# A DLRM tower: eight tables looked up by one-hot products instead of nine, the products moved in four stores and four loads, and the first layers of the MLP placed in the second tile

### What is the reference?

```python
e = stack([tbl_f[ids[:, f]] for f in range(26)], axis=1)          # 2048 x 26 x 128
combined = concatenate([dense[:, None, :], e], axis=1)             # 2048 x 27 x 128
interactions = einsum('bnd,bmd->bnm', combined, combined)
z = concatenate([dense, interactions[:, TRIU_I, TRIU_J]], axis=1)  # 128 + 351
h = concatenate([z, dense], axis=1)                                # 607
h = maximum(h @ W_top1 + b_top1, 0)                                # 512
h = maximum(h @ W_top2 + b_top2, 0)                                # 256
y = h @ W_top3                                                     # 1
```

### Which lines change?

Table 7 is gathered, so that eight tables are looked up by one-hots and eighteen vectors are gathered; the ring of one-hots has 20 places instead of 11. In a unit after the first the lookups 0 to 4 stand before each of the first tile's turns, the pairs of the unit before are split after the first tile's dots, and the layers of the MLP stand between the second tile's turns. The scratch has the products of one pair in one row. So a unit is stored in four transfers, one for each quadrant of 32 partitions, and loaded in four instead of thirteen. The last tile's four stores and four loads are shared between the SyncE, ScalarE and GpSimd queues. The weights' loads wait for the last table.

```diff
@@ -23,7 +23,7 @@
 LAST = UNITS - 1
 
 
-ONE_HOT = [1, 10, 13, 14, 15, 22, 0, 2, 7]
+ONE_HOT = [1, 10, 13, 14, 15, 22, 0, 2]
...
 PAIR_CHUNKS = 3
 PAIR_ROWS = PAIRS // PAIR_CHUNKS
 J_PER_CHUNK = PAIR_ROWS // PAIR_K
-ACT_PARTS = 6
-SPLIT_PARTS = PAIR_CHUNKS * SAMPLES_PER_GROUP
-PAIR_PARTS = SPLIT_PARTS + 1
+PAIR_PARTS = PAIR_CHUNKS + 1
...
-ONE_HOT_RING = 11
+ONE_HOT_RING = 20
 ACC_BANKS = 4
...
@@ -130,57 +127,45 @@
     elif u == LAST:
         yield from last_unit_steps(j)
     elif j == 0:
-        yield "look up", u + 1, 0
-        yield "turn", u, j, 0
-        yield "look up", u + 1, 1
-        yield "turn", u, j, 1
-        yield "turn", u, j, 2
-        yield "look up", u + 1, 2
-        for g in range(3, BANKFULS):
+        for g in range(BANKFULS):
+            yield "look up", u + 1, g
             yield "turn", u, j, g
         yield "dots", u, j, 0
-        yield "look up", u + 1, BETWEEN[j]
+        yield "look up", u + 1, BANKFULS
         yield "dots", u, j, 1
-        for i in range(H1_CHUNKS):
-            yield "hidden", u - 1, i
     else:
-        yield "look up", u + 1, 4
+        yield "look up", u + 1, BANKFULS + 1
         yield "turn", u, j, 0
+        for g in range(1, 3):
+            yield "hidden", u - 1, 2 * g - 2
+            yield "hidden", u - 1, 2 * g - 1
+            yield "turn", u, j, g
+        for k in range(BANKFULS + 2, ONE_HOT_TABLES - 1):
+            yield "look up", u + 1, k
+        yield "turn", u, j, 3
         for i in range(H1_CHUNKS, HIDDEN):
             yield "hidden", u - 1, i
-        yield "look up", u + 1, 5
-        yield "turn", u, j, 1
-        yield "look up", u + 1, 6
+        yield "turn", u, j, 4
+        yield "dots", u, j, 0
+        yield "look up", u + 1, ONE_HOT_TABLES - 1
+        yield "dots", u, j, 1
         yield "scores", u - 1
-        yield "turn", u, j, 2
-        for k in range(7, ONE_HOT_TABLES - 1):
-            yield "look up", u + 1, k
-        for g in range(3, BANKFULS):
-            yield "turn", u, j, g
-        yield "dots", u, j, 0
-        yield "look up", u + 1, BETWEEN[j]
-        yield "dots", u, j, 1
 
 
 def last_unit_steps(j):
 
     u = LAST
-    if j == 0:
-        for g in range(BANKFULS):
-            yield "turn", u, j, g
-        yield "dots", u, j, 0
-        yield "hidden", u - 1, 0
-        yield "dots", u, j, 1
-        for i in range(1, H1_CHUNKS):
-            yield "hidden", u - 1, i
-    else:
-        for g in range(BANKFULS - 1):
-            yield "turn", u, j, g
-        yield "hidden", u - 1, H1_CHUNKS
-        yield "turn", u, j, BANKFULS - 1
-        yield "dots", u, j, 0
+    for g in range(BANKFULS):
+        if j == 1 and g == BANKFULS - 1:
+            yield "hidden", u - 1, H1_CHUNKS
+        yield "turn", u, j, g
+        if j == 1 and g < H1_CHUNKS:
+            yield "hidden", u - 1, g
+    yield "dots", u, j, 0
+    if j == 1:
         yield "hidden", u - 1, H1_CHUNKS + 1
-        yield "dots", u, j, 1
+    yield "dots", u, j, 1
+    if j == 1:
         yield "scores", u - 1
 
 
...
-
-    products = nc.dram_tensor("products_scratch", [P, VECTORS * UNIT_GROUPS], F32).ap()
-    products_last = [
-        nc.dram_tensor(f"products_last{j}", [P, VECTORS * GROUPS], F32).ap() for j in range(TILES_PER_UNIT)
-    ]
-
-    def diagonals(scratch, g):
-
-        quadrants = scratch.rearrange("(s n) (m g) -> (n m) s g", s=SAMPLES_PER_GROUP, g=g)
-        return quadrants[0 : PAIR_J * ROW_STEP].rearrange("(j k) s g -> j k s g", k=ROW_STEP)
+    products = nc.dram_tensor("products_scratch", [VECTORS * VECTORS, UNIT], F32).ap()
+    products_store = products.rearrange("(n m) (s g) -> n m s g", m=VECTORS, g=UNIT_GROUPS)
+    products_store_tile = products.rearrange(
+        "(n m) (j s g) -> n m j s g", m=VECTORS, j=TILES_PER_UNIT, g=GROUPS
+    )
+    products_diag = products[0 : PAIR_J * ROW_STEP, :].rearrange("(j k) x -> j k x", k=ROW_STEP)
 
     ctx = ExitStack()
     with ctx:
...
         LOADS = 16 * PAIR_PARTS
+        STORES = 16 * SAMPLES_PER_GROUP
 
...
@@ -391,23 +371,42 @@
 
         block = ctx.enter_context(nc.Block())
 
-        def load_pairs(engine, part, scratch, g, first, landed):
-
-            diag = diagonals(scratch, g)
-            if part < SPLIT_PARTS:
-                c, quadrant = part // SAMPLES_PER_GROUP, part % SAMPLES_PER_GROUP
-                j0 = c * J_PER_CHUNK
+        def load_pairs(engine, part, cols, landed):
+
+            if part < PAIR_CHUNKS:
+                j0 = part * J_PER_CHUNK
                 j1 = min(j0 + J_PER_CHUNK, PAIR_J)
-                first += quadrant * g
-                dst = pairs_t[0 : (j1 - j0) * PAIR_K, c, first : first + g]
-                src = diag[j0:j1, 1 : PAIR_K + 1, quadrant, :]
+                dst = pairs_t[0 : (j1 - j0) * PAIR_K, part, cols]
+                src = products_diag[j0:j1, 1 : PAIR_K + 1, cols]
             else:
                 main = (PAIR_J - (PAIR_CHUNKS - 1) * J_PER_CHUNK) * PAIR_K
-                dst = pairs_t[main:PAIR_ROWS, PAIR_CHUNKS - 1, first : first + SAMPLES_PER_GROUP * g].rearrange(
-                    "p (s g) -> p s g", g=g
-                )
-                src = diag[0 : PAIR_ROWS - main, PAIR_K + 1]
+                dst = pairs_t[main:PAIR_ROWS, PAIR_CHUNKS - 1, cols]
+                src = products_diag[0 : PAIR_ROWS - main, PAIR_K + 1, cols]
             engine.dma_start(dst, src).then_inc(landed, 16)
+
+        def quadrant(s):
+
+            return slice(s * QUADRANT, s * QUADRANT + VECTORS)
+
+        def store_last(engine, j, s, stored):
+
+            engine.dma_start(
+                products_store_tile[:, :, j, s, :], prods[quadrant(s), :, j * GROUPS : (j + 1) * GROUPS]
+            ).then_inc(stored, 16)
+
+        def load_last(engine, j, part, landed):
+
+            load_pairs(engine, part, slice(j * P, (j + 1) * P), landed)
+
+        def last_tile_stored(engine):
+
+            engine.wait_ge(last_stored[1], STORES - 16)
+            engine.wait_ge(pool_stored, 16)
+
+        def last_tile_out(engine):
+
+            for b in range(HALVES):
+                engine.wait_ge(dots_read[b], TILES)
 
         @block.gpsimd
         def _(pool):
@@ -437,6 +436,12 @@
                                 out=rows[:, j, n, :], out_offset=None, in_=tables[f],
                                 in_offset=bass.IndirectOffsetOnAxis(ap=ids_all[:, col : col + 1], axis=0),
                             ).then_inc(rows_landed[j][g], 16)
+            last_tile_out(pool)
+            pool.wait_ge(pairs_landed, LAST * LOADS)
+            store_last(pool, 1, POOL_PART, pool_stored)
+            last_tile_stored(pool)
+            pool.wait_ge(acc_read, ACC_USE["hidden", LAST - 1, H1_CHUNKS - 1] + 1)
+            load_last(pool, 1, POOL_PART, pool_landed)
 
         @block.sync
         def _(sp):
...
                     sp.wait_ge(pairs_landed, u * LOADS)
-                sp.dma_start(products, prods[:].rearrange("p m g -> p (m g)")).then_inc(prods_stored, 16)
+                for s in range(SAMPLES_PER_GROUP):
+                    sp.dma_start(products_store[:, :, s, :], prods[quadrant(s), :, :]).then_inc(prods_stored, 16)
                 if u + 2 < UNITS:
                     load_ids((u + 2) * ID_GROUPS + 1)
-                sp.wait_ge(prods_stored, (u + 1) * 16)
+                sp.wait_ge(prods_stored, (u + 1) * STORES)
                 if u == 0:
                     sp.wait_ge(w1_ready, W1_READY)
                 else:
                     sp.wait_ge(acc_read, ACC_USE["hidden", u - 1, H1_CHUNKS - 1] + 1)
                 for part in range(PAIR_PARTS):
-                    load_pairs(sp, part, products, UNIT_GROUPS, 0, pairs_landed)
-
-            def move_last(j):
-
-                for b in range(HALVES):
-                    sp.wait_ge(dots_read[b], LAST * TILES_PER_UNIT + j + 1)
-                sp.dma_start(
-                    products_last[j], prods_last[:, j].rearrange("p m g -> p (m g)")
-                ).then_inc(last_stored[j], 16)
-                sp.wait_ge(last_stored[j], 16)
-                sp.wait_ge(acc_read, ACC_USE["hidden", LAST - 1, H1_CHUNKS - 1] + 1)
...
@@ -513,9 +507,10 @@
             sp.dma_start(ids_all[:, first_ids:], ids_v[:, first_ids:]).then_inc(ids_landed, 16)
             for k in range(3, ONE_HOT_TABLES):
                 load_table(k)
-                if k == ONE_HOT_TABLES - 2:
+                if k == ONE_HOT_TABLES - 3:
                     load_ids(2)
             load_ids(3)
+            sp.wait_ge(table_landed[ONE_HOT_TABLES - 1], 16)
             sp.dma_start(
                 w1_dense_parts[:], w1[0 : 2 * DIM, :].rearrange("(h p) o -> p h o", p=DIM)
             ).then_inc(w1_dense_landed, 16)
...
@@ -534,8 +529,21 @@
             for b in range(HALVES):
                 sp.wait_ge(dots_done[b], LAST * TILES_PER_UNIT)
             sp.dma_start(w1_last, w1_pairs).then_inc(w1_last_landed, 16)
-            for j in range(TILES_PER_UNIT):
```

(63 more changed lines are left out.)

### What did one profiled run look like?

How to read it: one execution, slowest core, us unless ns; L and a number is a source line. 1 busy time by engine, 2 the same in 40 slices (tenths; PEclk the granted TensorE clock), 3 DMA queues, 4 the chain that set the end, 5 groups by cost and what they waited for, 6 DMA issues and landing times.

```text
span 478.2 us, 14416 instructions
## 1 busy us (share of the span) xinstructions
PE 349.9 (73%) x6232; PEld 328.1 (69%) x6232; DVE 219.8 (46%) x664; ACT 172.3 (36%) x339; POOL 269.4 (56%) x280
## 2 busy tenths in 40 slices
PE   0684388996988389874998289864989199816886
PEld 0573377995978389863898289764989199705786
DVE  1674478893365344662375244563376236301000
ACT  1444153252342324451353324451353324432512
POOL 6777777537765762777167753777267743710000
PEclk9985589997997869995999779995999789977998
DMA  6457742513313431254024422163124411232120
GB/s 168 165 183 194 191 142 65 186 57 92 95 50 115 113 82 60 52 172 107 19 84 124 133 68 62 51 179 99 30 77 151 122 49 34 57 114 88 34 55 3
DMA packets 32683, 46.90 MB, mean 98 GB/s; under 512 B 19274, under 2 KB 21962, under 8 KB 32621
## 3 DMA queue, kind: packets, MB, share of 16 engines
q1 hardware_dynamic: 23161, 28.06, 18.7%
q0 software_dynamic: 8704, 17.84, 14.7%
q10 hardware_dynamic: 756, 0.09, 0.1%
HBM read 38.88 MB, written 7.09 MB: 96 GB/s over the span
## 4 chain that ended last, share of the span: by engine, by line
PE 52%; DMA 20%; SPq 13%; ACT 5%; issue 4%; DVE 3%; ACTq 1%; DVEq 0%
SPq L410 13%; PE dots L795 11%; PE acc L761 11%; PE acc L762 10%; DMA E<-table_in 9%; PE acc L821 6%; PE acc L837 5%; DMA products_scratch<-prods 5%; DMA prods<-table_in 3%; PE acc L813 3%; DMA pairs_t<-products_scratch 3%; ACT E L594 2%; DVE one_hot L686 2%; PE turned L775 2%; PE acc L849 1%
## 5 line engine op out<-in xcount | busy, mean ns | idle before, releaser
L436 POOL DMA_INDIRECT rows<-table_in,ids_all x272 | 268.6, 987 | 151.2 <-issue 78.6
L686 DVE TENSOR_SCALAR one_hot<-ids_spread,row_number 125x256 fp32r<-125x256 int32 x624 | 190.5, 374 | 95.6 <-PE acc L762 78.4
L761 PE MATMUL acc<-one_hot,table_hi 125*128 125x256 f32 x624 | 172.3, 312 | 36.5 <-DVE one_hot L686 36.5
L762 PE MATMUL acc<-one_hot,table_lo 125*128 125x256 f32 x624 | 163.8, 297 | 0.0
L761 PEld LDWEIGHTS acc<-one_hot,table_hi 125*128 125x128 f32 x624 | 129.1, 207 | 41.5 <-issue 27.2
L762 PEld LDWEIGHTS acc<-one_hot,table_lo 125*128 125x128 f32 x624 | 129.8, 208 | 1.0 <-issue 0.9
L795 PE MATMUL dots<-E 128*27 128x27 f32 x4096 | 54.7, 202 | 83.8 <-ACT E L594 76.4
L795 PEld LDWEIGHTS dots<-E 128*27 128x27 f32 x4096 | 46.6, 113 | 93.5 <-ACT E L594 79.4
L580 ACT COPY E<-acc 128x128 f32<-128x128 f32 x144 | 46.4, 433 | 104.0 <-PE acc L762 103.7
L594 ACT COPY E<-turned 128x512 f32<-128x512 f32 (+1 forms) x80 | 80.2, 1050 | 2.1 <-PE turned L775 2.0
L775 PE MATMUL turned<-identity,rows 128*128 128x128 f32 x288 | 42.7, 279 | 3.1 <-ACT E L594 2.8
(11 more groups left out here) (38 smaller groups left out, 163.3 us busy)
## 6 DMA issues: line engine op xcount, KB each, us to landing
ids_spread<-one_hot_ids_in SPq DMA_DIRECT2D x24, 384.0 KB
products_scratch<-prods SPq DMA_DIRECT2D x7, 864.0 KB, 4.5
rows<-table_in,ids_all POOLq DMA_INDIRECT x272, 2.5
E<-table_in SPq DMA_DIRECT2D x5, 500.0 KB
pairs_t<-products_scratch SPq DMA_DIRECT2D x56, 29.2 KB
late_stages<-table_in SPq DMA_DIRECT2D x2, 625.0 KB
rows<-dense_in SPq DMA_DIRECT2D x8, 128.0 KB
products_last<-prods SPq DMA_DIRECT2D x2, 432.0 KB, 3.0
```

The source lines that it names most:

```text
L436: pool.indirect_dma_start(out=rows[:, j, n, :], out_offset=None, in_=tables[f], in_offset=bass.IndirectOffsetOnAxis(ap=ids_all[:, col : co ...
L686: nc.vector.tensor_scalar(one_hot[:r, i % ONE_HOT_RING, :], ids_spread[:r, n % 2, k % PER_ID_GROUP, :], row_number[:r, kind, c : c + 1], N ...
L761: nc.tensor.matmul(bank[:, :UNIT], table_hi[:r, c0 + c, :], hot, start=(c == 0), stop=False)
L762: nc.tensor.matmul(bank[:, :UNIT], table_lo[:r, c0 + c, :], hot, start=False, stop=(c == chunks_of[k] - 1)).then_inc(one_hot_used, 1)
```

### How fast was the old version?

| what | value |
| --- | --- |
| time, median of 3 | 478.48 us (478.21 to 481.64) |
| the profiled execution: its time, its span | 480.14 us, 478.2 us |
| granted TensorE clock over the span | 0.882 |
| busy: TensorE matmul, VectorE, ScalarE, GpSimd | 349.9, 219.8, 172.3, 269.4 us |
| last table copied by ScalarE (end) | 62.6 us |
| first gather for the third unit (start) | 102.8 us |
| last store of a whole unit (start) | 418.1 us |
| last dot products of the last unit (end) | 456.2 us |

### What happened to the run time?

Faster: a run takes 11.7% less time than it did.

The changed kernel takes 423.81 us (median of 4, 420.37 to 424.73) beside 478.73 us for the kernel before: ratio 0.8835, 95% interval 0.878 to 0.8889. That is 55 us less; the forecast was 404 us, 75 less, with a range of 386 to 438.

The account below looks back on a forecast made before the run. The prediction took a loop of waits (store, loads, split, dots) as the bound. Gathers from 96 us, six units of 45 us to 366, 8 for landing, turn and dots, tail 22, plus 8: 404 us, range 386 to 438.

Parts of the forecast that it names:

- The wait for the split goes: Ahead of the first tile's dots: moving the split to the second tile removes about 10 us of TensorE's wait a unit.
- The start: Before the third unit's gathers: a table and twenty comparisons of 0.37 us less bring their begin from 102.8 to 96 us.
- GpSimd at 45 us a unit: In each unit: 36 gathers of 1.25 us take 45 us, use up GpSimd's lead and set the last unit.
- The 8 us that the prediction had added for packets and late pairs: Over the run: 8 us added for packets that hold gathers up and pairs a little late, 396 to 404.
- 8 us from the last gather to the last products: At the end of the last unit: landing, turn and dots after the last gather take 8 us.
- The tail: From the last dots to the end of the kernel: 22 us, as before the change.
- TensorE's unit of 40 to 41 us: In each unit: 53.1 us less about 10 of the wait less 20 matmuls of 0.12 us gives 40 to 41.
- The store of 256-byte runs: Products' store in each unit: 2,916 packets of 62 ns on 16 engines take 11 us instead of 3.9.
- The strongest way to the other side: Slower case: store and GpSimd's part of the last one exceed 25 us, TensorE waits every unit, about 485 us; slower 0.04.

### Why the prediction had the direction right, and the size too large

**The main cause of the 55 us.** In the kernel before, ScalarE had to split the pairs of the unit before, whose loads were still under way, before it could copy the last transposed bankful of the first tile, and TensorE waited for that copy ahead of the tile's dot products. Its waits between 130 and 400 us (us in total, times, longest):

```profile
PE dots L795 <- ACT E L594: 57.1, 10, 10.2
ACT pairs_hi L573 <- DMA pairs_t<-products_scratch: 37.7, 5, 7.8
```

The new order of steps, which takes this wait away, is the largest part that an experiment shows by itself. The eight tables, the longer ring and the held weights gave about as much together, and the new transfers took 15 us back. By medians:

- The new order of steps alone, in the kernel before, took 443.2 us: 34 us faster. Taken out of the changed kernel, it left 450.0 us: 26 us slower. Whichever way it is tried, it is worth 26 to 34 us.
- Eight tables, the ring of 20 and the held weights, added to the new order with the old transfers, brought 443.2 down to 408.4 us: 35 us. Of that, the weights' hold was worth about 3 us, with intervals that overlap, and the ring nothing when each was undone in the changed kernel. What is left, some 30 us, goes with the ninth table, by subtraction only: that table was not tried by itself, and in the changed kernel the wait for ids may have hidden a part of what the hold and the ring are worth. Between the two profiled executions (437.5 and 405.9 us) all three parts together show 8.7 us up to the first unit's products, 9.5 in the unit behind them, 8.9 in the next five and 4.5 at the end. The first of these holds scatter: the new order alone, which changes nothing up to there, stood at 86.3 us where the kernel before stood at 90.4. The gain of the first two units is not the order's: of the 22.7 us won up to the second unit's products, 21.0 stayed when the order of before was put back into the changed kernel.
- Four stores and four loads, as they stand in the changed kernel, cost 15 us: with one store and thirteen loads the same kernel took 408.4 us, and not 423.8. The cost comes from one load that stands behind the stores: with the load of the ids issued ahead of them the same four stores and four loads took 398.95 us. That is 9 us less than with the one store and thirteen loads, behind whose store the ids' load is issued after 0.4 us.

**The wait for the split goes: right.** TensorE's idle time ahead of the dots fell from 13.0 us a unit to 2.7, and the split had its pairs in time but once. The products of the second unit, for one, were stored from 129.7 us on, and ScalarE split their pairs at 157.2 without having waited for the loads; only the split at 384.6, in the last unit, waited for them, 4.5 us. The change of the granted clock goes with it: in the kernel before, the stretch of 218 to 231 us, behind a wait of 10.2 us, was granted 0.70 of full speed, and in the changed kernel the four quarters of a unit were granted 1.00, 0.86, 1.00 and 1.00.

**The start: the right number by the wrong way.** The prediction let the third unit's gathers begin at 96 us instead of 102.8, by taking off a table and twenty comparisons of 0.37 us. What those gathers wait for are TensorE's first transposes of the second unit, which free the rows. The third unit's gathers did begin at 96.7 us. But the transposes were done at 89.0 us, 13.0 us earlier than the 102.1 of the kernel before, and not 7. In the changed kernel GpSimd was not held by them at all: it came to that place without a gap, and its own 72 gathers made the 96.7.

**GpSimd at 45 us a unit: right in size, wrong in place.** A gather starts every 1.25 us, and 36 take 45 us: in the changed kernel from the third unit on the units' first gathers began 45.1, 45.1, 44.9, 45.6 and 48.1 us apart. The prediction let the gathers end at 366 us, and they ended at 374.9, 8.9 later: between 130 and 400 us GpSimd waited 13.1 us for transposes to free its rows, most of it in the last two units. The 8 us that the prediction had added for packets and late pairs cover these 8.9 by luck. But then it put 8 us from the last gather to the last products, as if TensorE stood waiting for it. They were 28.6 us apart, since TensorE had ended the last unit but one only at 371.0 us, and had the whole last unit ahead of it, 32.5 us. So GpSimd did not set the last unit. That is the term of the sum that missed by 20 us. The tail was 19.0 us instead of 22.

**The failed step behind it: TensorE's unit of 40 to 41 us.** The prediction made it by taking waits and matmuls from the unit of the kernel before, and nothing was put in for a wait that the change could bring. The unit was 48.4 us. The four stores stand on the queue ahead of the load of the ids for look-ups 3 to 5, and the new order wants look-up 3 earlier, between the first tile's turns. The ids came 11.2 us after the store was begun, and TensorE stood 20.9 us in five such waits. With that one load issued ahead of the stores the unit took 42.35 us and the kernel 398.95, which is 25 us less. There the forecast of GpSimd came true as well: TensorE waited 7.2 us for gathers in the last unit, the units' first gathers stayed 45.0 to 45.7 us apart to the end, and the last products followed the last gather by 8.9 us. Of the remaining 1.3 to 2.3 us a unit over the forecast's 40 to 41, about 1.5 are waits for the low part of the pairs (7.7 us in 5 waits between 130 and 341 us), which the kernel before does not have.

**The store of 256-byte runs: longer, as forecast, by a price that was wrong.** The prediction gave it 11 us, for 2,916 packets of 62 ns, the queue's mean, on 16 engines. In the last whole unit of the changed kernel it took 7.9 us from the first issue (371.67) to the last landing (379.53), beside 3.7 for the one large store in the same unit of the kernel before:

```profile
371.67 0.80 SPq L489
372.47 0.05 issue
372.52 0.76 SPq L489
373.28 0.05 issue
373.33 1.20 SPq L489
374.52 0.04 issue
374.57 4.96 DMA products_scratch<-prods
```

The hardware queue's packets, MB and share of 16 engines, from 371.7 to 379.5 us and from 375.5 to 379.0:

```profile
q1 hardware_dynamic: 2952, 0.75, 43.8%
q1 hardware_dynamic: 1761, 0.44, 58.6%
```

The first row is 43.8% x 16 x 7.8 us over 2,952 packets, 18.5 ns each and not 62. At that price 16 engines would have been done in 3.4 us (an estimate, 2,916 x 18.5 ns over 16). That the 11 us came near the 7.9 is luck: what was left out is that the 16 engines' time was not all taken, only 58.6% of it in the second row, and that the four issues follow one another.

What I had not seen is whom the store delays. I looked at the chain store, loads, split, and not at the other transfers on the same queue. The Trainium skill, page "DMA: Bandwidth & Descriptors", section "Specifications", asks for at least 512 bytes a transfer for full rate. This case agrees so far as it goes: 864 KB in one store with runs of 6.9 KB took 3.7 us, and 729 KB in four stores with runs of 256 bytes took 7.9. The same page of the Trainium skill, section "Why a DMA increments its semaphore by 16 and not by 1", says that the number of engines a transfer is spread over is the largest up to 16 that divides the slowest dimension of both its sides; by that rule a store of 27 partitions would run on 9, an estimate. The 58.6% of 16 engines, 9.4, in the row above is near to it, in a stretch in which the stores were nearly all that the hardware queue moved; the row is a mean over the engines and shows none of them by itself. No run had the same runs on all 16 engines, so how much of the 7.9 us goes to run length and how much to the spread stays open.

**The strongest way to the other side** was that the stores and loads would outlast the first tile, for about 485 us. They did not: over the whole run TensorE waited 12.0 us, in 7 waits of at most 2.7, for the low part of the pairs.

### What carries over to other kernels?

When a transfer is made longer or split in several, list all that stands behind it on the same queue and when each of these is needed; the chain that the transfer belongs to is only one of them. Here one load moved ahead of the stores was worth 25 us of 424. A wait that sits in an in-order list of steps is removed by moving the step, not by shortening what it waits for: with four loads instead of thirteen and the step in its old place, 10.6 of 11.7 us stayed. And a sum that ends "engine X sets the end" has to be checked against where the other engine stands at that time: here GpSimd was done 28.6 us before the last products.

### What did the runs show of the hardware?

- Four stores of 729 runs of 256 bytes took 0.83, 0.79, 2.41 and 2.11 us to issue one behind the other from SyncE. One store of 128 runs of 6.9 KB took 0.33 us to issue.
- A packet of 256 bytes of these stores took 18.5 ns of a DMA engine, where the queue's mean packet in the kernel before took 62 ns; from 375.5 to 379.0 us they took 58.6% of the time of the 16 engines.
- A gather was started every 1.25 us (0.94 busy, 0.30 between) on GpSimd in nearly all of the run, whether the hardware queue had 23,161 or 37,266 packets; the packets did not slow it as I had allowed for.
